# Attention maxima: one head of four reduced two tiles at a time in every round, single-head placement, three RC buffers

**Profile.** How to read it: one execution, slowest core, us unless ns; L and a number is a source line. 1 busy time by engine, 2 the same in 40 slices (tenths; PEclk the granted TensorE clock), 3 DMA queues, 4 the chain that set the end, 5 groups by cost and what they waited for, 6 DMA issues and landing times. The chain is left out here.

```text
span 3619.3 us, 60121 instructions
## 1 busy us (share of the span) xinstructions
PE 3169.1 (88%) x23469; PEld 1637.2 (45%) x23509; DVE 2591.5 (72%) x5604; ACT 1834.8 (51%) x3336; POOL 987.1 (27%) x843
## 2 busy tenths in 40 slices
PE   4679876798988999999889998989899799898899
PEld 3212223565652222222256665657677223232677
DVE  8787869887758999999487774463534788884433
ACT  2232222577756777777667773313222257677221
POOL 0345643668630000000196670000300311211100
PEclk9889978899997999999999998989899689999899
DMA  1000000211106000000021110000300500000100
GB/s 51 9 1 1 0 0 12 68 31 36 32 14 211 1 1 1 1 1 1 4 78 29 34 29 29 2 26 1 94 1 1 174 1 30 33 1 1 45 1 12
DMA packets 72849, 99.76 MB, mean 28 GB/s; under 512 B 11748, under 2 KB 51688, under 8 KB 72360
## 3 DMA queue, kind: packets, MB, share of 16 engines
q1 hardware_dynamic: 72568, 95.92, 9.0%
HBM read 62.81 MB, written 19.45 MB: 23 GB/s over the span
## 5 line engine op out<-in xcount | busy, mean ns | idle before, releaser
L1963 ACT ACTIVATE AR<-ps 128x1024 f32<-128x1024 f32 (+2 forms) x756 | 717.8, 995 | 287.3 <-PE ps L1864 218.9
L2046 DVE TENSOR_REDUCE AR<-ps 128x1 f32<-128x512 f32 x1296 | 808.9, 683 | 48.9 <-PE ps L1833 48.2
L1864 PE MATMUL ps<-AR 32*128 32x512 bf16 (+3 forms) x4992 | 532.0, 374 | 10.2 <-ACT AR L1963 6.2
L1833 PE MATMUL ps<-AR 32*128 32x512 bf16 (+3 forms) x1664 | 478.1, 395 | 46.6 <-DVE AR L2046 14.2
L1881 PE MATMUL ps<-AR 128*32 128x512 f32 (+3 forms) x3328 | 435.7, 596 | 4.1 <-ACT AR L1968 3.6
L2614 DVE SCALAR_TENSOR_TENSOR X<-ps,AR,X 128x128 f32<-128x128 f32 x512 | 143.6, 344 | 345.6 <-PE ps L2455 345.3
L2455 PEld LDWEIGHTS ps<-AR 128*128 128x128 f32 x3072 | 362.9, 192 | 60.4 <-issue 47.5
L1833 PEld LDWEIGHTS ps<-AR 32*128 32x128 bf16 x1664 | 119.8, 92 | 551.6 <-DVE AR L2046 412.1
L2455 PE MATMUL ps<-AR 128*128 128x128 f32 x3072 | 363.1, 275 | 0.0
L2430 PE MATMUL ps<-XT,AR 128*128 128x512 f32 x672 | 307.7, 594 | 0.1
L210 POOL TENSOR_TENSOR rs<-rs,halves 128x4 f32<-128x4 f32 x48 | 49.5, 1031 | 822.2 <-DVE rs L202 822.1
(11 more groups left out here) (323 smaller groups left out, 5465.9 us busy)
## 6 DMA issues: line engine op xcount, KB each, us to landing
AR<-AR SPq DMA_DIRECT2D x124, 128.0 KB, 2.3
AR<-in_c_rot SPq DMA_DIRECT2D x64, 128.0 KB, 2.2
AR<-in_L3f_w SPq DMA_DIRECT2D x30, 256.0 KB, 5.4
rows_KA<-AR SPq DMA_DIRECT2D x32, 128.0 KB, 2.4
AR<-scr_bias SPq DMA_DIRECT2D x32, 128.0 KB, 3.2
AR<-in_L2f_w SPq DMA_DIRECT2D x30, 128.0 KB, 2.9
AR<-rows_KC SPq DMA_DIRECT2D x7, 512.0 KB, 6.6
rows_QA<-AR SPq DMA_DIRECT2D x24, 128.0 KB, 2.4
```

What stands on the lines that cost most here:

```text
L1833: e.matmul(g.bank[b][:, 0:w], QA[rows, q, 128 * i:128 * i + 128], KA[rows, q, 512 * first:512 * first + w], start=way != "kept", stop=True ...
L1864: t = e.matmul(g.bank[h][:, lo:512], K[32 * h:32 * h + 32, q, 128 * kt:128 * kt + 128], Q[32 * h:32 * h + 32, q, queries], start=y == 0, s ...
L1963: e.activation(dst[:, :, lo:512], src[:, :, lo:512], ACT.Exp, scale=self.scale).then_inc(*s.up("exp" if u else "left", k, i, *((1,) if u e ...
L2046: e.tensor_reduce(o, g.bank[b][:, 0:w], AXX, ALU.max).then_inc(*s.up("reduced", k, n, h, st, kc))
```

**Old kernel.**

| | before |
|---|---|
| median of 3 runs | 3621.11 us (3619.93 to 3625.42) |
| profiled execution: time | 3621.11 us |
| profiled execution: span | 3619.3 us |
| granted TensorE clock, mean | 0.926 |
| PE busy | 3169.1 us (88%) |
| DVE busy | 2591.5 us (72%) |
| ACT busy | 1834.8 us (51%) |
| POOL busy | 987.1 us (27%) |

**Computes.**

```python
def _L1_attn_ref(x, wq, bq, wk, bk, wv, bv, wo, bo):
    ...
    def proj(w, b):
        return (jnp.einsum('bld,ed->ble', x, w) + b).reshape(B, L, H, Dh).transpose(0, 2, 1, 3)
    q, k, v = (proj(wq, bq), proj(wk, bk), proj(wv, bv))
    scale = 1.0 / math.sqrt(H)
    scores = jnp.einsum('bhqd,bhkd->bhqk', q, k) * scale
    attn = jax.nn.softmax(scores, axis=-1)
    out = jnp.einsum('bhqk,bhkd->bhqd', attn, v)
    out = out.transpose(0, 2, 1, 3).reshape(B, L, D)
    return jnp.einsum('bld,ed->ble', out, wo) + bo
```

**Modification.** In rounds 1 to 15 of the full stage, head 1 of each four now goes the kept and met way; heads 0, 2 and 3 still go alone. `NQ` gets two buffers and is made by GpSimd once per round (`turn_sign`) instead of once in all. In the steps of the full stage each head's tile is now placed by itself, spread over the four places in a step, as in the causal stage; before, two heads stood together at the first place and the others at the third. The negated-query matmuls of a pair of heads are issued ahead of the second ones. `RC` has three buffers instead of four in both stages, and the causal stage makes its V rows later, beside the maxima, instead of in its opening.

```diff
@@ allocate
-        self.RC = ar.f32(4, 512)
+        self.RC = ar.f32(3, 512)
@@
-            self.NQ = ar.bf16(512)
+            self.NQ = ar.bf16(2, 512)
@@ way
-        if self.causal or n:
+        if self.causal or (n and h != 1):
             return "alone"
         return "met" if kc % 2 else "kept"
@@ lay_plan
-            if causal and x < len(self.parts) and not j:
-                self.plan_rows(c)
@@
-        side = [] if causal else [0, 1, 2, 3]
+        side = [0, 1, 2, 3]
@@
-            if causal:
-                order = [x[y] + (2 * x[y][1] + z,) for y in range(3) for x in pairs if y < len(x) for z in range(2)]
-                slots = [[x for y, x in enumerate(order) if 4 * y // max(4, len(order)) == z] for z in range(4)]
-            else:
-                order = [x[y] for y in range(3) for x in pairs if y < len(x)]
-                slots = [order[0:1], [], order[1:], []]
+            order = [x[y] + (2 * x[y][1] + z,) for y in range(3) for x in pairs if y < len(x) for z in range(2)]
+            slots = [[x for y, x in enumerate(order) if 4 * y // max(4, len(order)) == z] for z in range(4)]
@@ tensor
-                    e.wait_ge(*s.at("minus", k))
+                    e.wait_ge(*s.at("minus", k, n))
                 for h, b, old in heads:
                     way, rows = self.way(n, h, kc), slice(32 * h, 32 * h + 32)
                     self.wait_left(e, s, old)
                     if way == "kept":
-                        e.matmul(g.bank[b], self.NQ[rows, 128 * st:128 * st + 128], KA[rows, q, chunk(kc)],
+                        e.matmul(g.bank[b], self.NQ[rows, n % 2, 128 * st:128 * st + 128], KA[rows, q, chunk(kc)],
                                  start=True, stop=False, skip_group_check=True)
+                for h, b, old in heads:
+                    way, rows = self.way(n, h, kc), slice(32 * h, 32 * h + 32)
                     first = kc + 1 if way == "kept" else kc - 1 if way == "met" else kc
@@ vector, and scalar and gpsimd alike
-                if y > 3:
-                    e.wait_ge(*s.at("third", k, *self.parts[y - 4]))
+                if y > 2:
+                    e.wait_ge(*s.at("third", k, *self.parts[y - 3]))
@@
+    def turn_sign(self, e, s, n):
+
+        gr, qc = self.rounds[n]
+        if n > 1:
+            e.wait_ge(*s.at("maxed", self.k, n - 2, 1, 3, 3))
+        e.wait_ge(*s.at(self.max_rows_in(gr, qc, False), self.k))
+        e.tensor_scalar(self.NQ[:, n % 2, :], self.rows["QA"][:, gr % self.slots, chunk(qc)], -1.0, 1.0, ALU.mult,
+                        ALU.mult).then_inc(*s.up("minus", self.k, n))
@@ gpsimd
+            if what == "max" and not self.causal:
+                n, st, kc, heads = x
+                if n + st + kc == 0 and heads[0][0] == 2:
+                    self.turn_sign(e, s, 0)
+                if heads[0][0] == 2 and st == 3 and kc == (0 if n else 2) and n < 15:
+                    self.turn_sign(e, s, n + 1)
@@
-                if not self.causal and y == len(self.parts) - 1:
-                    e.wait_ge(*s.at(self.max_rows_in(*self.rounds[0], False), k))
-                    e.tensor_scalar(self.NQ, self.rows["QA"][:, 0, chunk(self.rounds[0][1])], -1.0, 1.0, ALU.mult,
-                                    ALU.mult).then_inc(*s.up("minus", k))
```

More of the change, by code:

```diff
@@ L1915, in scalar @@
                     e.wait_ge(*s.at("rc_pool", k, c, j))
-                    e.activation(piece, self.RC[:, y % 4, :], ACT.Copy).then_inc(*s.up("piece", k, c, j, 1))
+                    e.activation(piece, self.RC[:, y % 3, :], ACT.Copy).then_inc(*s.up("piece", k, c, j, 1))
                 else:
@@ L1923, in scalar @@
                 e.wait_ge(*s.at("remainder", k, c, j))
-                e.activation(self.P[:, j, 1, chunk(c)], self.RC[:, y % 4, :], ACT.Copy).then_inc(*s.up("piece", k, c, j, 2))
+                e.activation(self.P[:, j, 1, chunk(c)], self.RC[:, y % 3, :], ACT.Copy).then_inc(*s.up("piece", k, c, j, 2))
                 if y == len(self.parts) - 1:
@@ L1990, in vector @@
                     e.wait_ge(*s.at(self.rot_name(c), k))
-                if y > 3:
-                    e.wait_ge(*s.at("third", k, *self.parts[y - 4]))
-                e.scalar_tensor_tensor(self.RC[:, y % 4, :], g.bank[b], self.bqk[:, j:j + 1], self.ROT[:, 0, chunk(c)],
+                if y > 2:
+                    e.wait_ge(*s.at("third", k, *self.parts[y - 3]))
+                e.scalar_tensor_tensor(self.RC[:, y % 3, :], g.bank[b], self.bqk[:, j:j + 1], self.ROT[:, 0, chunk(c)],
                                        ALU.add, ALU.mult).then_inc(*s.up("rotated", k, c, j, 0))
@@ L2001, in vector @@
                 y, c, j, b = x
-                rest, piece = self.RC[:, y % 4, :], self.P[:, j, 0, chunk(c)]
+                rest, piece = self.RC[:, y % 3, :], self.P[:, j, 0, chunk(c)]
                 e.wait_ge(*s.at("piece", k, c, j, 1))
@@ L2086, in gpsimd @@
         for what, *x in self.plan:
+            if what == "max" and not self.causal:
[4 more added lines that the diff above has]
+                    self.turn_sign(e, s, n + 1)
             if what == "compact" and self.causal:
                 y, c, j, _, _, _ = x
-                rest = self.RC[:, y % 4, :]
+                rest = self.RC[:, y % 3, :]
                 e.wait_ge(*s.at("rotated", k, c, j, 1))
@@ L2094, in gpsimd @@
                 e.wait_ge(*s.at("piece", k, c, j, 2))
-                e.tensor_tensor(self.P[:, j, 2, chunk(c)], self.RC[:, y % 4, :], self.P[:, j, 1, chunk(c)],
+                e.tensor_tensor(self.P[:, j, 2, chunk(c)], self.RC[:, y % 3, :], self.P[:, j, 1, chunk(c)],
                                 ALU.subtract).then_inc(*s.up("third", k, c, j))
-                if not self.causal and y == len(self.parts) - 1:
-                    e.wait_ge(*s.at(self.max_rows_in(*self.rounds[0], False), k))
-                    e.tensor_scalar(self.NQ, self.rows["QA"][:, 0, chunk(self.rounds[0][1])], -1.0, 1.0, ALU.mult,
-                                    ALU.mult).then_inc(*s.up("minus", k))
             if what == "close":
```

**Forecast.** VectorE was taken to set the full attention stage's pace at 2.60 us per step; 0.10 us saved over 240 steps gave 24 us, other terms 1 us or less or unpriced: 3597 us, range 3567 to 3624 us.

**Effect.** The edit cost 0.87% of the run time.

The changed kernel takes 3657.11 us (median of 4 runs, 3642.74 to 3661.61) against 3623.27 us before: a ratio of 1.0087, 95% interval 1.0056 to 1.0116. It is slower by about 34 us; a gain of 24 us was forecast. The profiled execution has a span of 3654.9 us, 35.6 us more than that of the kernel before.

A forecast was written before the change was run, and what follows sets the result against it.

The forecast's parts named there:

- 0.10 us per step would remain of VectorE's relief: Full attention stage: of 0.27 us VectorE saves per step, 0.10 us remains, 24 us over 240 steps.
- the step with the Relu: Full stage, one of two alternating steps: the Relu brings ScalarE to 2.54 us, more than the step's reductions cost VectorE.
- the one with the two-tile reduction: Full stage, the other alternating step: VectorE takes 3 x 0.62 + 0.7 = 2.56 us.
- relief of VectorE shortens the step until ScalarE is full: Full stage, averages per step: VectorE falls from 2.49 to 2.22 us, ScalarE rises from 1.94 to 2.24 us.
- TensorE's added work: Full stage, from round 1 on: TensorE gains one matmul per two steps; its work grows, no time given.
- the Relu would about fill ScalarE's gap: Full stage: the 0.60 us Relu about fills ScalarE's 0.55 us gap ahead of its exponentials, where it waits for scores.
- The term put at -0.10 us per step: Full stage: the step gets 0.10 us shorter, 24 us over 240 steps.
- spreading the four tiles over the step helps: Full stage: spreading the four maxima over the step helps VectorE's supply; no size given.
- The slower case that the prediction named: Full stage: Relus and doubled head-1 matmuls delay exponentials; steps stay 2.60 us or grow 0.07 us; 3638 us; slower 0.13.
- three buffers and the later V rows are worth 1 us or less: Both attention stages: three instead of four RC buffers and later V rows matter 1 us or less either way.

**Why the prediction was wrong.**

The prediction had the kernel 24 us faster; it became 34 us slower, 1.0087 times the time before. The larger cause is in the full attention stage: head 1's tiles in twos lengthen a round of four heads by 512 queries from 41.7 to 43.0 us, +21.9 us for the stage. The rest is in the causal stage, where three staging buffers instead of four and the later V rows cost about 7 to 12 us in the timed runs. It was 19.6 us longer in the traced execution, some 12 us of which go with more time at TensorE's lower clock.

**That 0.10 us per step would remain of VectorE's relief: wrong, and the step that failed first.** The forecast counted 0.27 us of VectorE per step, up to 65 us in all, and took 0.10 us as what remains, without a sum that gives it. Its own figures pointed the other way. It priced the step with the Relu at 2.54 us and the one with the two-tile reduction at 2.56 us, 5.10 us for two, and set that against 2.60 us per step. But 2.60 us is an average that holds the extra work at each round's end. A plain step before the change was four reductions, 2.47 us on VectorE, and its exponentials came every 2.48 us. Two plain steps took 4.97 us, so 5.10 us for two was a loss, unless the three ring banks carry slack from one step to the next. Two steps of the changed kernel did take 5.10 us. That the sum agrees is in part luck, as its parts don't: the step over the Relu took 2.71 us and the other 2.39 us.

**That relief of VectorE shortens the step until ScalarE is full, with TensorE's added work named but given no price: wrong.** VectorE did set the pace before, idle only 8.8 us of 300 us, but another limit lay just below. With VectorE's relief and the Relu kept, but the extra matmul left out, a round took 41.56 us against 41.93 us with every tile reduced alone. So the relief, less what the Relu cost, was worth 0.37 us per round, or 5.5 us over 15 rounds, and not 0.27 x 16 = 4.3 us per round. TensorE's remaining waits for the Relu's bank, 7.0 us in 300 us or about 1.0 us per round, would by estimate not make up the difference. The extra matmul that had no price cost 1.40 us per round.

The trace of the kernel before shows a limit of this kind at the full stage's end, where no maxima are left and VectorE is all but idle. ScalarE's exponentials, then 1,755 to 1,785 us by engine (PE, PEld, DVE, ACT, POOL busy, then the clock):

```profile
1762.45 3.88 ACT L1963 ACTIVATE AR<-ps 128x1024 f32<-128x1024 f32 x4 [0.73 <-PE ps L1864]
1767.05 3.88 ACT L1963 ACTIVATE AR<-ps 128x1024 f32<-128x1024 f32 x4 [0.73 <-PE ps L1864]
```

```profile
1755.00:1785.00 30.00, 29.34 (x264) 7.19 (x262) 0.55 (x2) 25.17 (x27) 0.00 (x0) 1.00 0.00 1
```

Two steps take 4.60 us there, 2.30 us each, with no reduction and no matmul for a maximum in them. So taking all of VectorE's work and all of those matmuls away would save only 2.48 - 2.30 = 0.18 us of a plain step, and the change took one reduction in eight away and added a matmul. The Trainium skill, Perfetto Trace Analysis, "Identifying the Most-Contended Engine", warns that matmul busy time is no fair measure of how close TensorE is to its limit. This trace agrees: TensorE shows 98% busy in that stretch and 97% between 1,300 and 1,600 us, where it does four matmuls more per step. What loop holds the round at 41.6 us was not isolated.

**That the Relu would about fill ScalarE's gap, and so cost part of the gain: right in kind, wrong in size.** It did fill the gap: ScalarE's 0.55 us of idle time ahead of the exponentials is gone where a Relu stands, and the pairs come 2.71 us apart there and 2.39 us apart in the next step, against 2.48 us with no Relu. The forecast saw only ScalarE's time. It left out that the Relu also holds one of three ring banks: it stands behind two exponentials, and TensorE stops at head 0's tile until that bank is read, 120 times for 0.33 us. It also left out that the Relu needs both matmuls of its tile: with the negated-query matmul left out the Relu started 1.84 us after its pair of exponentials began and the step took 2.49 us, with the matmul in place 2.06 us and 2.71 us. The term put at -0.10 us per step measured +0.08 us. Neither load does this by itself: with the Relu cut to 64 columns the round took 41.8 us, with the negated-query matmul left out 41.6 us, with both in place 43.0 us. The step had room for the Relu or for the matmul, but not for both.

**That spreading the four tiles over the step helps: right where head 1 goes in twos.** With the tiles in pairs again the round took 44.3 us instead of 43.0 us. With every tile reduced alone, spreading (with the sign change that GpSimd still made each round) cost 0.26 us per round (41.93 against 41.67).

**The slower case that the prediction named** was Relus and doubled matmuls delaying the exponentials, by 0.07 us on a 2.60 us step. The step grew by 0.08 us. This was the mechanism in the full stage, without the bank; it had been given a chance of 0.13, and it lacked the causal stage.

**That three buffers and the later V rows are worth 1 us or less: wrong by nearly an order of magnitude.** Without the extra matmul the full stage took as long as before the change (726.2 us against 726.8 us), but the kernel, its causal stage as changed, was still 10.3 us slower (interval 3 to 15 us). In all five kernels with that causal stage, the changed one among them, 7 to 12 us are left when the full stage's difference is taken off that of the timed runs. With four buffers put back in the causal stage the kernel took 3647.5 us, with the V rows put back 3642.3 us, instead of 3657.1 us. The buffers could have been counted from the trace of before. A part of the opening (one chunk of 512 tokens of K or of Q) may start on its buffer only when GpSimd's last operation on that buffer's old part is done. Before, with four buffers, VectorE began the fourth part at 2,825.69, and GpSimd finished the first only at 2826.68 + 1.16 = 2,827.84:

```profile
2825.69 0.74 DVE L1993 SCALAR_TENSOR_TENSOR AR<-ps,AR,WR 128x512 f32<-128x512 f32 x1
2826.35 0.73 DVE L1998 SCALAR_TENSOR_TENSOR AR<-ps,AR,WR 128x512 f32<-128x512 f32 x1
...
2826.68 1.16 POOL L2095 TENSOR_TENSOR AR<-AR 128x512 bf16<-128x512 f32 x1
```

With three buffers the fourth part needs the first one's buffer, so it must wait 2827.84 - 2825.69 = 2.15 us, and each later part about as long. In the trace after, the fourth part waits 1.12 us and the four behind it 2.16 to 2.20 us:

```profile
2842.45 0.75 DVE L1989 SCALAR_TENSOR_TENSOR AR<-ps,AR,WR 128x512 f32<-128x512 f32 x1 [1.12 <-POOL AR L2106]
...
2846.66 0.75 DVE L1989 SCALAR_TENSOR_TENSOR AR<-ps,AR,WR 128x512 f32<-128x512 f32 x1 [2.20 <-POOL AR L2106]
2847.32 0.74 DVE L1994 SCALAR_TENSOR_TENSOR AR<-ps,AR,WR 128x512 f32<-128x512 f32 x1
2847.98 0.68 DVE L2001 TENSOR_TENSOR AR<-AR 128x512 f32<-128x512 f32 x1
2850.83 0.75 DVE L1989 SCALAR_TENSOR_TENSOR AR<-ps,AR,WR 128x512 f32<-128x512 f32 x1 [2.17 <-POOL AR L2106]
...
2855.03 0.75 DVE L1989 SCALAR_TENSOR_TENSOR AR<-ps,AR,WR 128x512 f32<-128x512 f32 x1 [2.19 <-POOL AR L2106]
```

A part takes 4.2 us instead of 2.6 us. The Trainium skill, Perfetto Trace Analysis, "Optimization Strategy", reads the same gap, repeated on the engine that should be saturated, as a sign that there may be too little space for the next tile. This trace agrees, with a gap of 2.2 us in four parts running, and no wait for GpSimd there with a fourth buffer.

The V rows were hidden before: TensorE and VectorE made them between the parts. Now they stand between the first maxima, on the way to the first close, which is where the first round's maxima are complete. One group of eight matmuls, before (at 2,825 us, clock 1.00) and after (at 2,864 us, clock 0.50), the second beside VectorE's wait for the next:

```profile
2825.50 1.05 PE L1811 MATMUL ps<-AR,XT 128*128 128x128 f32 x8
```

```profile
2864.30 2.08 PE L1805 MATMUL ps<-AR,XT 128*128 128x128 f32 x8
...
2870.02 0.69 DVE L2013 TENSOR_TENSOR AR<-ps,AR 128x512 f32<-128x512 f32 x1 [1.26 <-PE ps L1805]
```

With the buffers put right and the V rows still late, the first close came 6.5 us later than before the change; with the V rows put right and three buffers, 9.3 us; with both as changed, 14.5 us.

**How much of the causal stage's loss is its work, and how much the clock.** Five of the kernels, the changed one among them, have the same causal code. They ended its last round 548.4 to 559.3 us after the stage's start, and those with more time at the low clock ended later: 548.4 us at 126 us, 553.3 at 144, 556.1 at 156, and 559.1 and 559.3 at 170. That is (559.3 - 548.4) / (170 - 126) = 0.25 us for each us more. The kernel before had 123 us of it and ended at 539.4 us. So by estimate 47 x 0.25 = 12 us of the 19.6 us come with the 47 us more at the low clock, and about 8 us are there at an equal clock, which agrees with the 7 to 12 us of the timed runs. The 47 us seem to be mostly those of the two traced executions. The mean granted clock of whole executions was 0.9219 over 33 of the kernels with the changed causal stage (0.917 to 0.927) and 0.9233 over 26 of the kernel before (0.916 to 0.929). By estimate that is about 10 us more at the low level in the whole kernel, a difference within its own error of about 12 us. By the same 0.25 us, the kernel with the V rows put back owes some 13 of the 15.6 us by which its last round ended earlier than the changed kernel's to 51 us less at the low clock. Whether the place of the V rows has a part in that clock isn't settled: its four timed runs had 0.925 to 0.929.

**What to carry to other kernels.**

When a second limit lies just under the one that sets the pace, work taken off that one and put on others buys little and can cost more. Compare plain steps with plain steps, not with an average that holds the work at a round's end, and look in the trace for a stretch without the work to be removed: its step is the shortest that taking the work away can reach. The further test is whether the receiving engines' queues and the buffers that the moved work holds are free at that very place in the step, not their average. A buffer count can be checked ahead of a change: in the trace with n buffers, compare the start of part y with the end of the last use of part y - (n - 1); a positive difference is the wait per part to come (2.15 us here, measured 2.16 to 2.20 us once it was running).

**What the runs showed of the hardware.**

TensorE's granted clock has two levels in these traces, 0.5 and 1.0, and the same eight fp32 matmuls took 2.08 us at the one and 1.05 us at the other. The Trainium skill, TensorE: Matmul & The Clock Gate, "What's actually happening", gives the levels as 1.2 and 2.4 GHz; the ratio of 1.98 agrees.

The spread between runs was not expected: the changed kernel's four timed runs lie 18.9 us apart, 19 runs of the kernel before 20.9 us, and the changed kernel's causal stage's last round varied by 10.9 us over five kernels with the same causal code, in step with the time at the low clock. A difference of 10 us in such a kernel therefore has to be looked for in the stage where it arises, as the round of the full stage, which repeated to 0.02 us within each trace and over the three kernels with the same full stage, could show.
